# The order of the first transfers and the number of warm-up products in a transformer-layer kernel

### Which function is being tuned?

```python
imp = (gelu(x @ W1 + b1) @ W2 + b2)[..., 0]          # W1: 256x64, W2: 64x1
idx = sort(top_k(imp, 64))
x_sel = x[idx]
k, v = split(x_sel @ Wkv)                            # 4 heads of 16
q = x @ Wq                                           # 16 heads of 16
q, k = rope(q, pos), rope(k, idx)
attn = softmax(where(idx > pos, -1e9, q @ k.T / 4)) * sigmoid(imp[idx])
x = layernorm(x + (attn @ v) @ Wo)
x = layernorm(x + ((silu(x @ gate_w.T * gate_s) * (x @ up_w.T * up_s)) @ down_w.T) * down_s)
```

### Which lines change?

`early` is now the first transfer on SyncE's queue, and ScalarE issues none. The first sequence comes behind it in two transfers, one for each chunk of 128 features, with a semaphore each. VectorE makes the high part of the first sequence in two copies, each as its chunk lands, and still makes the low part in one subtraction. `h_mm` waits for its own chunk. There are nine warm-up products in place of eleven.

```diff
-        l_xT = [sem(f"l_xT{b}") for b in range(NB)]
+        l_xT0 = [sem(f"l_xT0_{c}") for c in range(DC)]
+        l_xT1 = sem("l_xT1")
...
         def _(sp):
-            sp.dma_start(xT[:, 0, :, :], xT_d[:, 0, :, :]).then_inc(l_xT[0], 16)
+            sp.dma_start(early[:, :], early_d).then_inc(l_early, 16)
+            for c in range(DC):
+                sp.dma_start(xT[:, 0, c, :], xT_d[:, 0, c, :]).then_inc(l_xT0[c], 16)
             sp.dma_start(wqkv[:, :, :], wqkv_d).then_inc(l_qkv, 16)
             sp.dma_start(const[:, :], const_d).then_inc(l_const, 16)
-            sp.dma_start(xT[:, 1, :, :], xT_d[:, 1, :, :]).then_inc(l_xT[1], 16)
+            sp.dma_start(xT[:, 1, :, :], xT_d[:, 1, :, :]).then_inc(l_xT1, 16)
...
         def _(act):
-            act.dma_start(early[:, :], early_d).then_inc(l_early, 16)
-
...
-            act.wait_ge(l_xT[1], 16)
+            act.wait_ge(l_xT1, 16)
...
-            dve.wait_ge(l_xT[0], 16)
-            v.tensor_copy(xT_hi[:, :, seq(0)], xT[:, 0, :, :]).then_inc(s_xhi, 1)
-            dve.wait_ge(s_xhi, 1)
+            for c in range(DC):
+                dve.wait_ge(l_xT0[c], 16)
+                v.tensor_copy(xT_hi[:, c, seq(0)], xT[:, 0, c, :]).then_inc(s_xhi, 1)
+            dve.wait_ge(s_xhi, DC)
             v.tensor_tensor(xT_lo[:, :, seq(0)], xT[:, 0, :, :], xT_hi[:, :, seq(0)].bitcast(F32), ALU.subtract).then_inc(s_xlo, 1)
...
-                pe.wait_ge(l_xT[b], 16)
+                pe.wait_ge(l_xT1 if b else l_xT0[c], 16)
...
-            WARM_UP = 11
+            WARM_UP = 9
```

### Where does the old version spend its time?

One profiled execution on the slowest core, in us unless ns is written; L12 is line 12 of the kernel. 1 busy time (PEld: TensorE's weight loads), 2 busy tenths in 40 slices (PEclk: granted clock), 3 DMA queues, 4 the chain that ended last, 5 costly groups with the idle time before them and its releaser, 6 DMA issues.

```text
span 111.5 us, 2116 instructions
## 1 busy us (share of the span) xinstructions
PE 100.1 (90%) x681; PEld 80.3 (72%) x681; DVE 78.0 (70%) x195; ACT 66.6 (60%) x143; POOL 61.0 (55%) x99
## 2 busy tenths in 40 slices
PE   5979998989887699979999989999999999999910
PEld 2327864577687497958887978888878797899910
DVE  1088988195999899967796964465554775478882
ACT  5017312887968057673969486844547645786870
POOL 1000009998201999998692933315787443599830
PEclk9999999999999999999999999999999999999995
DMA  2899952800000000000000000000000000000244
GB/s 69 266 394 384 396 212 24 353 6 0 3 0 0 6 0 3 0 3 0 6 0 0 0 0 6 0 0 0 0 0 6 3 0 0 0 9 0 100 135 141
DMA packets 3643, 7.04 MB, mean 63 GB/s; under 512 B 1328, under 2 KB 2608, under 8 KB 3376
## 3 DMA queue, kind: packets, MB, share of 16 engines
q1 hardware_dynamic: 3488, 6.76, 17.0%
q10 hardware_dynamic: 144, 0.14, 0.6%
HBM read 5.85 MB, written 1.05 MB: 62 GB/s over the span
## 4 chain that ended last, share of the span: by engine, by line
PE 57%; POOL 14%; DVE 10%; issue 6%; DMA 5%; ACT 4%; POOLq 0%; DVEq 0%; ACTq 0%
PE bank L989 6%; DMA early<-early_dram 5%; PE middle L1030 5%; PE bank L1041 5%; PE middle L1041 5%; PE bank L901 4%; PE front L1030 4%; PE bank L1010 4%; PE front L1041 4%; PE bank L1030 4%; PE bank L911 3%; PE front L962 3%; POOL gu_lo L382 3%; PE bank L906 3%; DVE nmax L729 2%
## 5 line engine op out<-in xcount | busy, mean ns | idle before, releaser
L357 POOL TENSOR_TENSOR wqkv<-qraw,table 128x256 f32<-128x256 f32 x8 | 5.7, 718 | 23.1 <-DVE xT_lo L698 15.8
L989 PEld LDWEIGHTS bank<-vblk,prT 128*128 128x128 f32 x128 | 15.5, 191 | 2.9 <-issue 1.7
L989 PE MATMUL bank<-vblk,prT 128*128 128x34 f32 x128 | 16.5, 274 | 0.5 <-ACT prT L535 0.4
L729 DVE TENSOR_REDUCE nmax<-front 128x16 f32<-128x1024 f32 x8 | 9.7, 1218 | 4.7 <-PE front L962 4.6
L392 POOL TENSOR_TENSOR hid_lo<-sh,hid_hi 128x512 fp32r<-128x512 f32 x7 | 9.0, 1292 | 6.7 <-ACT hid_hi L475 6.7
L736 DVE TENSOR_TENSOR sh<-front,nmax 128x512 f32<-128x512 f32 x16 | 10.3, 686 | 0.3
L549 ACT ACTIVATE pr<-sh 128x512 f32<-128x512 f32 x16 | 10.0, 626 | 0.4 <-DVE sh L736 0.4
L535 ACT ACTIVATE prT<-middle 128x512 f32<-128x512 f32 x16 | 9.5, 592 | 1.1 <-PE middle L973 1.1
L973 PE MATMUL middle<-const,pr 128*128 128x128 f32 x64 | 9.7, 274 | 0.0
L542 ACT ACTIVATE oT<-bank 128x256 f32<-128x256 f32 x8 | 3.0, 380 | 9.9 <-PE bank L911 9.7
L1010 PE MATMUL bank<-wo,oT 128*128 128x256 f32 x32 | 8.8, 397 | 0.0
(11 more groups left out here) (140 smaller groups left out, 267.9 us busy)
## 6 DMA issues: line engine op xcount, KB each, us to landing
ffn_mem<-gu_dram SPq DMA_DIRECT2D x1, 1408.0 KB, 8.7
xT_mem<-xT_dram SPq DMA_DIRECT2D x2, 512.0 KB, 6.3
xT_mem<-x_dram SPq DMA_DIRECT2D x1, 1024.0 KB, 4.9
out_dram<-ffn_mem SPq DMA_DIRECT2D x8, 128.0 KB, 1.7
ffn_mem<-dw_dram SPq DMA_DIRECT2D x1, 768.0 KB, 9.8
const<-const_dram SPq DMA_DIRECT2D x1, 451.5 KB, 6.5
wqkv<-wqkv_dram SPq DMA_DIRECT2D x1, 384.0 KB, 5.8
wo<-wo_dram SPq DMA_DIRECT2D x1, 256.0 KB, 7.7
```

Source lines behind the costliest of these rows:

```text
L729: v.tensor_reduce(nmax[:, g % 2, :, :], front[:, :, :].rearrange("p i (h r) -> p i h r", r=KS), AX.X, ALU.max, negate=True).then_inc(s_nma ...
L989: last = mm(pv_bank[:, at:at + 2 * (HD + 1)], prT[:, k % 3, j, :], vblk[:, g // NT, kv, :, :], start=True, stop=True)
```

### How fast was the old version?

| what | value |
|---|---|
| median of 3 runs | 113.52 us (113.5 to 113.53) |
| the profiled execution, time | 113.32 us |
| its span in the profile | 111.5 us |
| PE busy | 100.1 us (90%) |
| DVE busy | 78.0 us (70%) |
| ACT busy | 66.6 us (60%) |
| chain that ended last, shares | PE 57%, POOL 14%, DVE 10%, issue 6%, DMA 5%, ACT 4% |
| transfer of `early` | 135.0 KB, 5.4 us to landing |
| transfer of each sequence of `xT` | 512.0 KB, 6.3 us to landing (median of two) |

### What did the forecast say?

The first 6 us were taken as bound by transfers; the projections need both the score path (gain 0.7 us) and VectorE's path (0.3 to 0.4), so the smaller counts: 113.52 - 0.4 = 113.1 us, 8 in 10 between 112.7 and 113.8.

### Faster or slower?

The changed kernel took 116.7 us (median of 4 executions, 114.74 to 118.13) against 113.53 us (113.5 to 114.17): slower. The execution profiled after took 114.74 us, span 113.0 us, against the span of 111.5 us before. It is the fastest of the four, so it shows the smallest part of the loss.

What follows compares the result with a forecast made beforehand.

Steps and rivals of the forecast that it cites:

- The early weights land near 4 us: Start of the kernel: the early weights' transfer, which landed at 6.08 us before, was estimated to land near 4 us.
- The first half lands near 4.8 us, the second near 5.9: First sequence's transfers: landings estimated at the rates of the kernel before, with the order of bytes changed, not the sum.
- VectorE's path: High part, low part and high weights before the first projection: second copy 0.38 for 0.69 us, gain 0.3 to 0.4 us.
- Nine warm-up products end near 5.1 us: TensorE's start: warm-up ends near 5.1 instead of 6.05 us; first half's products then run while the second half travels.
- the score path: Warm-up and importance-score products before the projections: end near 6.5 instead of 7.23 us, a gain of 0.7 us.
- The rival: Products start at 1.2 GHz; score products and first projection take twice as long, end near 114.6 us; slower by over 0.2%: 0.19.
- From the first projection, at 8.48 us before, the chain shifts with it: Everything from 8.48 us on: dependent work that should shift with the first projection, carrying the gain to the end.

### Why was the prediction wrong?

The forecast was 113.1 us (112.7 to 113.8); the change took 116.7. The main cause, as far as it was traced, is TensorE's clock. With nine warm-up products as the only edit to the kernel before, TensorE idled from 4.93 to 6.08 us, the granted clock stood at half from 7.9 to 11.4, and the time went from 113.43 us to 114.68 and 114.7 in two executions, 117.12 and 117.27 in two more. The execution of 114.7 us was traced, and so was the change's fastest, of 114.74: there the same fall makes 1.29 of the 1.39 us by which the second projection is late.

The second cost is the split of the first sequence, through a second half that lands late: alone it gave 114.8 us for 113.37, ratio 1.0091 (1.0049 to 1.0133). In the changed kernel with eleven warm-up products and two more between the halves, where no fall of the clock is listed before 20 us, the traced execution was still 1.0 us longer than the kernel before, with the first projection 0.92 us late. Moving the early weights to SyncE's queue, alone, cost and gained nothing: 113.54 us, ratio 1.0013 (0.9994 to 1.0032).

The costs do not simply add up. In the changed kernel the late high weights were ready at 8.79 us, but TensorE, at half clock, was busy with the four products ahead of the projection to 9.15, so the late data hid behind slow products. What made the change's other executions longer still, up to 118.13 us, is open.

- **The early weights land near 4 us.** They did better: 2.2 us after their issue at 0.72, about 2.9. It was worth nothing, since the score products also need the sequence and stand behind the warm-up products: with the queue moved alone they began at 5.98 us for 6.12.
- **The first half lands near 4.8 us, the second near 5.9, because the order of the bytes changes but not their sum.** This step failed. In the changed kernel the halves were copied from 5.96 and 6.63 us. With the split alone the first came at 5.08, near the estimate, and the second at 6.70. The sequence in one transfer was there at 5.93, and at 5.76 even with the early weights ahead of it. The estimate dated the landings by counting bytes at the rates of the kernel before. The rates did not hold: with queue and split both changed, three traces moved 239 to 275 kB between 2.8 and 5.0 us and copied the first half at 5.96 to 6.08; with one of the two edits or none, 479 to 541 kB moved. Nor did the count date the landing: with the split alone that stretch moved 532 kB, and the second half was late all the same.
- **VectorE's path gains 0.3 to 0.4 us if the second half lands as the whole did.** The condition failed, so the sign turned. The second copy did take 0.43 us for 0.69, but it started at 6.63 for 5.93: the high weights were begun 0.44 us later (8.24 for 7.80). With the split alone, at full clock, the first projection began 0.43 us later (8.91 for 8.48).
- **Nine warm-up products end near 5.1 us and the score products of the first half then run.** This step failed too. They ended at 4.97, and with no data there TensorE idled to 6.07. The forecast counted the two products as 0.7 us gained on the score path; they were what kept TensorE at work until the data came, and without them the clock fell.
- **The rival: the products are still at 1.2 GHz when they start, and the kernel ends near 114.6 us.** It named the clock, and any end slower by over 0.2% was given 0.19. Its order was off: the score products still ran at the full clock (1.11 us with nine products alone, as before), and the fall to half came behind them, from 7.9 to 11.4 us. With every transfer where it was, it slowed the four products behind them from 0.70 to 1.13 us and the first projection from 0.89 + 0.57 to 1.58 + 0.64, and put the second projection 1.23 us back. Its size was off too: the score products and the first projection take 1.11 + 0.89 + 0.57 = 2.57 us in the kernel before, not 1.5. So the profiled execution of the change (114.74) comes close to 114.6 in part by luck.
- **From the first projection, at 8.48 us before, the chain shifts with it.** That held, for a loss as for a gain: +1.39 us at the second projection, +1.38 at the first attention scores (22.05 for 20.67), +1.5 at the end. A second fall of the clock from 35 to 38.7 us added a microsecond and lost it again in a wait for GpSimd; with the queue moved alone the clock fell in the same place (0.69 from 35 to 38.7 us), and that execution took 113.25 us.

The Trainium skill's page "TensorE: Matmul & The Clock Gate", section "Part 1: The HAM clock gate", says that the low level is the default, that activity releases it, and that the point of the change differs between runs of one kernel. These traces agree: the first warm-up products follow each other at the low level's pace (0.43 us for 512 columns), and eleven of them took 4.87 us in one run and 3.88 in another. The skill's page "DMA: Bandwidth & Descriptors", section "Issuing engines are not separate DMA queues", says that transfers issued by different engines run on the same DMA engines and interleave, and that issuing from several only saves the time of issuing. The run with the queue moved alone agrees in its time, at a ratio of 1.0013; the early weights themselves landed 2.2 us after their issue at the head of SyncE's queue, for 5.4 beside it.

Open: why two transfers of 256 KB end later than one of 512 KB over the same bytes was not settled; a transfer in rows of another length was not tried. Why an idle microsecond brought the early fall in the traces of the change and of nine products alone, and 1.14 us of it did not in the run with two products between the halves, was not separated from the added work. No execution near 118 us of the changed kernel was traced.

### What carries over to other kernels?

Warm-up products are not idle time to be trimmed: set their end by when the first data really land, read from the trace of the changed transfers, and leave TensorE no pause in front of its first real work. Splitting a first transfer pays only if its last piece lands no later than the whole did (here 6.63 to 7.41 us for 5.93); look at the last piece, because everything that needs both halves waits for it. When two edits are tied together by an estimate (earlier data, so fewer warm-up products), measure the first before making the second.

### What did the runs show of the hardware that was not expected?

- In the traces of the change and of nine warm-up products alone, an idle microsecond of TensorE was followed by 1.1 to 1.3 us of work at full clock, and only then by half clock, from 7.9 to 11.4 us.
- The change spread the times: 114.74 to 118.13 us for the change, against 113.5 to 114.17 for the kernel before beside it.
- A reading of 1.00 at the start of a trace is not proof of full clock. Two weight loads of the warm-up in the kernel before, from its timeline:

```profile
2.43 0.15 PEld L1089 LDWEIGHTS bank<-maskT 128*128 128x128 bf16 x1 [0.28 <-issue]
...
2.86 0.15 PEld L1089 LDWEIGHTS bank<-maskT 128*128 128x128 bf16 x1 [0.28 <-issue]
```

They follow each other by 0.43 us for products of 512 columns, 512 / 0.43 = 1.2 columns per ns, in a stretch that lists 1.00. In the run with two products between the halves the last warm-up loads follow each other by 0.21 us, 2.4 columns per ns. So the first pace is that of 1.2 GHz. A listed mean clock need not explain a time either: two executions with nine warm-up products took 117.12 and 117.27 us at a mean of 1.00 and 0.999. They were not traced, and what made them longer is open.
